# A graph network on one core: 44 gathered steps and 54 counted blocks in layer 0 (48 and 50 before), and counting one-hots made by one tensor-scalar a column

### What is the reference?

```python
h = jnp.maximum(_layernorm(x, axis=-1), 0.0)
x = x + _L0_gnn_ref(h, src, dst, 12500)       # layer 0
h = jnp.maximum(_layernorm(x, axis=-1), 0.0)
x = x + _L1_gnn_ref(h, edge_index, edge_type_65, ...)   # layers 1 and 2

def _L0_gnn_ref(src_emb, edge_src, edge_dst, n_dst):
    ...
    src_norm = jnp.clip(out_deg, 1.0) ** (-0.5)
    dst_norm = jnp.clip(in_deg, 1.0) ** (-0.5)
    h_src = src_emb * src_norm[:, None]
    msgs = h_src[edge_src]
    agg = jax.ops.segment_sum(msgs, edge_dst, num_segments=n_dst)
    return agg * dst_norm[:, None]

def _rgcn_conv(x, src, dst, edge_type, W_r, W_root, b):
    ...
    out = jnp.einsum('nrd,rdk->nk', mean, W_r)
    return out + x @ W_root + b
```

### Which lines change?

There are 44 gathered steps and 54 counted blocks in turns of two kinds: one with a gathered step and one with a counted block only. The loop body now holds ten turns, eight of them with a gathered step (`BODY`), and runs five times. One gathered and one counted block are finished after the last turn. The one-hots of a chunk are written by 16 tensor-scalars (8 of 128 columns, 8 of 100) with the node's number as an f32 scalar from memory, where two tensor-tensors compared bf16 copies of it, broadcast over eight columns. The numbers are kept as f32 without the pairs. The queue of stores (SP) and ACT follow the same turns as PE and DVE; their hunks are left out.

```diff
+Turn = namedtuple("Turn", "s m n u v y s_half n_half h_half loads gathers then")
...
     KR = K + 2
     KS = K - 3
 
-    Q = S // 2 - S // 2 % 2
+    BODY = (1, 0, 1, 1, 1, 1, 0, 1, 1, 1)
+    BG, BH = sum(BODY), len(BODY)
+    BODIES = (NBK - 5) // (BG + BH)
+    LEAVE = NBK - 3 - BODIES * (BG + BH)
+    LAST = LEAVE // 2 - (1 - LEAVE // 2 % 2)
+    Q = 1 + BODIES * BG + LAST
     NH = NBK - 1 - Q
+    ALONE = NH - 1 - BODIES * BH - LAST
     ND = P // 2
     CC = 8
     CHUNKS = ND // CC
...
-        node_lo = flat(rr)[:, 0:2 * D].bitcast(bf16).rearrange("p (v c b) -> p v c b", v=2, b=2)
-        node_hi = flat(rr)[:, 2 * D:4 * D].bitcast(bf16).rearrange("p (v c b) -> p v c b", v=2, b=2)
+        node_lo = flat(rr)[:, 0:2 * D].rearrange("p (v c) -> p v c", v=2)
+        node_hi = flat(rr)[:, 2 * D:4 * D].rearrange("p (v c) -> p v c", v=2)
...
+        def turns_from(i, s, m, kinds, then):
+
+            out = []
+            for k, gathers in enumerate(kinds):
+                n = s + m
+                out.append(Turn(s=i * BG + s, m=i * BH + m, n=i * (BG + BH) + n, u=s % 2, v=m % 2, y=n % 2,
+                                s_half=i * (BG // 2) + s // 2, n_half=i * ((BG + BH) // 2) + n // 2,
+                                h_half=i * ((BG + BH) // 2) + (n - 1) // 2, loads=i * (BH // 2) + (m + 1) // 2 + 1,
+                                gathers=gathers, then=kinds[k + 1] if k + 1 < len(kinds) else then))
+                s, m = s + gathers, m + 1
+            return out
+
+        def body_turns(i):
+            return turns_from(i, 1, 1, BODY, BODY[0])
+
+        FIRST = turns_from(0, 0, 0, (1,), BODY[0] if BODIES else 1)[0]
+        LEAVING = turns_from(0, 1 + BODIES * BG, 1 + BODIES * BH, (1,) + (0,) * ALONE + (1,) * (LAST - 1), 0)
+
+        def spread_root_at(n):
+
+            return 2 * n + 2
 
...
+                def pe_turn(now):
+                    s, m, n, gathers = now.s, now.m, now.n, now.gathers
+                    more, first = not isinstance(m, int) or m + 1 < NH, now is FIRST
                     if first:
                         for j in range(J - 1):
-                            add_tiles(s, u, j, half, 0, K)
+                            add_tiles(s, now.u, j, now.s_half, 0, K)
                         pe.wait_ge(part_ready, 4 * PARTS)
-                    more = gathers or Q + 1 < NH
-                    if not first:
-                        pe.wait_ge(y_read[0], s * (2 * YC) - YC + 1)
-                    count_chunk(s, 0)
-                    pe.wait_ge(applied_read, s + 1)
-                    turn_block(0, s, u)
+                    else:
+                        pe.wait_ge(y_read[0], n * YC - YC + 1)
+                    count_chunk(m, 0)
+                    pe.wait_ge(applied_read, m + 1)
+                    if gathers:
+                        turn_block(0, s, now.u)
                     for k in range(1, CHUNKS):
-                        count_chunk(s, k)
+                        count_chunk(m, k)
                         if k == 3 and not first:
-                            pe.wait_ge(hT_ready[0], s * 2 - 1)
-                            turn_h(0, s * 2 - 1)
-                        if k == 6:
+                            pe.wait_ge(hT_ready[0], n - 1)
+                            turn_h(0, n - 1)
+                        if k == 6 and gathers:
                             if not first:
-                                pe.wait_ge(hT_ready[0], s * 2)
-                            turn_h(0, s * 2)
+                                pe.wait_ge(hT_ready[0], n)
+                            turn_h(0, n)
                         if gathers and k <= 6 and not first:
-                            add_tiles(s, u, (k - 1) // 3, half, *THIRDS[(k - 1) % 3])
-                    pe.wait_ge(block_read[0], s + 2)
+                            add_tiles(s, now.u, (k - 1) // 3, now.s_half, *THIRDS[(k - 1) % 3])
+                    if gathers:
+                        pe.wait_ge(block_read[0], s + 2)
                     if more:
-                        turn_slots(s + 1)
-                    apply_with_y(s, ([] if first else [(s * 2 - 1, 1)]) + [(s * 2, 0)], more,
-                                 (s, u, J - 1, half, 0, K) if gathers else None)
+                        turn_slots(m + 1)
+                    ys = ([] if first else [(n - 1, 1 - now.y)]) + ([(n, now.y)] if gathers else [])
+                    apply_with_y(m, ys, more, (s, now.u, J - 1, now.s_half, 0, K) if gathers else None)
 
                 turn_slots(0)
                 pe.wait_ge(tr_read, 4 * TG)
-                both(0, 0, 0, True, True)
-                with pe.Fori(0, Q // 2 - 1) as i:
-                    for u in range(2):
-                        both(i * 2 + 1 + u, 1 - u, i + u, True)
-                both(Q - 1, 1, Q // 2 - 1, True)
-                both(Q, 0, Q // 2, False)
-                for m in range(Q + 1, NH):
-                    n = Q + m
-                    pe.wait_ge(y_read[0], n * YC + 1)
-                    for k in range(CHUNKS):
-                        count_chunk(m, k)
-                        if k == 3:
-                            pe.wait_ge(hT_ready[0], n)
-                            turn_h(0, n)
-                    pe.wait_ge(applied_read, m + 1)
-                    if m + 1 < NH:
-                        turn_slots(m + 1)
-                    apply_with_y(m, [(n, n % 2)], m + 1 < NH)
-                pe.wait_ge(hT_ready[0], Q + NH)
-                turn_h(0, Q + NH)
-                pe.wait_ge(hT_ready[0], Q + NH + 1)
-                for c in range(YC):
-                    transform_chunk(0, Q + NH, c, (Q + NH) % 2)
+                pe_turn(FIRST)
+                if BODIES:
+                    with pe.Fori(0, BODIES) as i:
+                        for now in body_turns(i):
+                            pe_turn(now)
+                for now in LEAVING:
+                    pe_turn(now)
+                n = Q + NH
+                pe.wait_ge(y_read[0], n * YC - YC + 1)
+                pe.wait_ge(applied_read, NH + 1)
+                turn_block(0, Q, 0)
+                for m in (n - 1, n):
+                    pe.wait_ge(hT_ready[0], m)
+                    turn_h(0, m)
+                    pe.wait_ge(hT_ready[0], m + 1)
+                    for c in range(YC):
+                        transform_chunk(0, m, c, m % 2)
 
...
-                step(V.tensor_copy(node_lo[:, v, :, :], slot_lo.unsqueeze(2).to_broadcast([P, D, 2])))
-                step(V.tensor_copy(node_hi[:, v, :, :], slot_hi.unsqueeze(2).to_broadcast([P, D, 2])))
+                step(V.tensor_copy(node_lo[:, v, :], slot_lo))
+                step(V.tensor_copy(node_hi[:, v, :], slot_hi))
 
             def chunk_onehots(m, v, k):
                 if k >= RING:
                     dve.wait_ge(hist_put, m * FILLS + 2 * (k - RING) + 2)
                 elif not isinstance(m, int) or m:
                     dve.wait_ge(hist_put, m * FILLS - FILLS + 2 * (k + CHUNKS - RING) + 2)
-                for to, of, n in ((lo_oh, node_lo, ND), (hi_oh, node_hi, NE // 2)):
-                    ins = V.tensor_tensor(
-                        to[k % RING].rearrange("p k (n b) -> p k n b", b=2),
-                        iota[:, 0:2 * n].rearrange("p (n b) -> p n b", b=2).unsqueeze(1).to_broadcast([P, CC, n, 2]),
-                        of[:, v, k * CC:(k + 1) * CC, :].unsqueeze(2).to_broadcast([P, CC, n, 2]), ALU.is_equal)
+                for c in range(CC):
+                    for to, of, n in ((lo_oh, node_lo, P), (hi_oh, node_hi, NE)):
+                        at = k * CC + c
+                        ins = V.tensor_scalar(to[k % RING][:, c, :], iota[:, 0:n], of[:, v, at:at + 1], None,
+                                              ALU.is_equal)
                 ins.then_inc(hist_oh_ready, 1)
...
+                def ahead(m, s, v, u, loads, gathers):
+
+                    match_slots(m, v, loads)
+                    split_slots(m, v)
                     if gathers:
-                        s_par[0] = par
-                        take_step(0, s, par)
+                        s_par[0] = u
+                        take_step(0, s, u)
                         make_onehot(0, s * J, 0)
                     for k in range(RING):
-                        chunk_onehots(s, par, k)
+                        chunk_onehots(m, v, k)
                     if gathers:
                         make_onehot(0, s * J + 1, 1)
                         make_onehot(0, s * J + 2, 2)
 
-                def both(s, par, loads, first=False, follows=True, gathers=True):
-                    root = var_root(s)
-                    if not first:
-                        take_counted(s - 1)
-                        add_to_x(s + Q, root - 1)
-                    chunk_onehots(s, par, RING)
-                    if not first:
-                        norm_x(s * 2 - 1, s + Q, root)
-                    take_gathered(s)
-                    ask_deg_root(edge_cnt[:, 2:3])
```

(177 more changed lines are left out.)

4 lines of the change are left out of this document (removed).

### What does the profiler show before the change?

One profiled execution on the slowest core, in us unless ns is written; L12 is line 12 of the kernel. 1 busy time (PEld: TensorE's weight loads), 2 busy tenths in 40 slices (PEclk: granted clock), 3 DMA queues, 4 the chain that ended last, 5 costly groups with the idle time before them and its releaser, 6 DMA issues.

```text
span 10938.9 us, 139773 instructions
## 1 busy us (share of the span) xinstructions
PE 4641.4 (42%) x38637; PEld 3418.2 (31%) x38637; DVE 5260.5 (48%) x19837; ACT 2377.7 (22%) x5994; POOL 8175.4 (75%) x8399
## 2 busy tenths in 40 slices
PE   5577777777544444444444444222222222222222
PEld 4455555555322222222222222222222222212222
DVE  9854444444577676676676666321222212212212
ACT  6755555555311111111111111000000000000000
POOL 6687777777477777777777777677777777777777
PEclk6788888888666666666666666555555555555555
DMA  3233333333444444444444444211111111111111
GB/s 81 53 113 120 121 119 119 119 121 121 146 149 141 141 143 144 145 141 141 150 141 141 146 144 141 62 28 28 28 28 28 28 28 28 28 28 28 28 28 39
DMA packets 487912, 1012.59 MB, mean 93 GB/s; under 512 B 193284, under 2 KB 238356, under 8 KB 487284
## 3 DMA queue, kind: packets, MB, share of 16 engines
q1 hardware_dynamic: 226100, 741.76, 18.4%
q0 software_dynamic: 261760, 270.20, 12.8%
HBM read 561.79 MB, written 452.87 MB: 93 GB/s over the span
## 4 chain that ended last, share of the span: by engine, by line
POOL 70%; issue 24%; DVE 3%; PE 1%; POOLq 1%; ACT 0%; DVEq 0%; DMA 0%; SPq 0%; ACTq 0%
POOL rows L764 43%; POOL w_parts L764 27%; DVE ystage L1426 2%; PE y_ps L1104 0%; PE block_ps L1189 0%; ACT scr L901 0%; POOLq L410 0%; POOLq L409 0%; DMA y_table<-ystage 0%; DVEq L1420 0%; SPq L434 0%; DVE scr L1549 0%; DVEq L1426 0%; POOLq L769 0%; DVE scr L1407 0%
## 5 line engine op out<-in xcount | busy, mean ns | idle before, releaser
L764 POOL DMA_INDIRECT rows<-y_table,idx_st x3234 | 3052.9, 944 | 1121.2 <-issue 1121.2
L764 POOL DMA_INDIRECT w_parts<-y_table,idx_st x3212 | 3032.0, 944 | 978.8 <-issue 978.8
L764 POOL DMA_INDIRECT rows<-h_table,idx_st x1584 | 1754.3, 1107 | 502.2 <-issue 501.9
L1532 DVE TENSOR_SCALAR rr<-rr 128x64 f32<-128x64 f32 x198 | 42.8, 216 | 4253.4 <-PE block_ps L1133 4253.4
L1294 PE MATMUL sums_ps<-onehot,rows 128*64 128x64 f32 x6468 | 761.3, 316 | 2684.8 <-DMA rows<-y_table,idx_st 2684.8
L1294 PE MATMUL sums_ps<-w_parts 128*64 128x64 f32 x6424 | 753.3, 315 | 2698.4 <-DMA w_parts<-y_table,idx_st 2698.4
L868 ACT ACTIVATE idx_st<-edges 128x11 int32 (+1 forms) x735 | 143.5, 210 | 6871.5 <-PE sums_ps L1294 4446.5
L1294 PEld LDWEIGHTS sums_ps<-onehot,rows 128*64 128x64 f32 x6468 | 712.1, 225 | 2761.5 <-issue 1352.7
L1294 PEld LDWEIGHTS sums_ps<-w_parts 128*64 128x64 f32 x6424 | 707.2, 225 | 2772.0 <-issue 2310.2
L892 ACT ACTIVATE ystage<-y_ps 128x512 f32<-128x512 f32 (+1 forms) x1782 | 1012.1, 568 | 968.5 <-PE y_ps L1104 814.0
L1471 DVE TENSOR_SCALAR_CACHE_REDUCE w_raw<-edges,step_key 128x384 bf16<-128x384 f32 x1568 | 850.5, 605 | 15.6 <-DVE step_key L1451 15.6
(11 more groups left out here) (219 smaller groups left out, 6713.8 us busy)
## 6 DMA issues: line engine op xcount, KB each, us to landing
y_table<-ystage SPq DMA_DIRECT2D x396, 768.0 KB, 3.7
edges<-key_row SPq DMA_DIRECT2D x198, 832.0 KB, 6.1
y_table<-ystage SPq DMA_DIRECT2D x198, 608.0 KB, 3.2
w_raw<-key_row SPq DMA_DIRECT2D x99, 832.0 KB, 6.9
rows<-y_table,idx_st POOLq DMA_INDIRECT x3234, 2.4
w_parts<-y_table,idx_st POOLq DMA_INDIRECT x3212, 2.4
rows<-h_table,idx_st POOLq DMA_INDIRECT x1584, 2.4
rr<-y_table SPq DMA_DIRECT2D x198, 64.0 KB, 1.8
```

The lines of the kernel that those rows point to most:

```text
L764: pool.indirect_dma_start(out=rows_of(l, u)[:, j, k, 0:D], out_offset=None, in_=table, in_offset=bass.IndirectOffsetOnAxis(ap=idx_of(l, u, ...
```

### How long did it take before?

| what | value |
|---|---|
| median of 3 runs | 10943.0 us (10941.56 to 10944.51) |
| the profiled execution, and its span | 10940.73 us, 10938.9 us |
| layer 0: first and last gather of it start | 507.1 us, 2742.9 us |
| its 1584 gathers on POOL: busy, idle before | 1754.3 us, 502.2 us, nearly all "issue" |
| first gather of layer 1 | about 2854 us |
| 1800.0 to 1900.0 and alike: POOL busy | 78% |
| 2000 to 2600 us: PE, DVE, ACT busy | 450.3, 287.7, 325.3 of 600 us |
| turns with both kinds: apart in time | 46.3 us |
| the first turn after them, with no gathered tiles | 36.6 us |

### What was expected?

POOL's gathers bounded layer 0 before; afterwards PE's turn, with DVE in front, would. 44 x 41.7 + 10 x 32 = 2155 us against 2290 us, minus 135 us, some 10 us given back: 10820 us, range 10715 to 10975 us.

### What happened to the run time?

New time over old: 0.993, so faster.

The changed kernel took 10864.0 us (median of 8 runs, 10858.15 to 10874.03), the kernel before 10942.3 us: a ratio of 0.993, 95% interval 0.9919 to 0.994, or 78 us less. The profiled execution of the kernel after took 10876.49 us, 2.5 us above the slowest of those 8, so the times inside it add up to less than 78 us.

The account below looks back on a forecast made before the run.

Parts of the forecast that it names:

- POOL's gathers pace layer 0, and the tensor-tensors hold them off: Layer 0: POOL's gathers take 47.0 us a gathered step, about 5 us of it from the counting one-hots as tensor-tensors.
- Narrow tensor-scalars do not hold POOL off: Layer 0's counting one-hots: the new form should free POOL, as a gather beneath eleven tensor-scalars took 0.95 us.
- the strongest rival: Layer 0: narrow bf16 tensor-scalars block POOL 11 to 13 us a turn, kernel about 11130 us; slower given 0.17 overall.
- Sixteen of them cost 2.1 to 2.7 us: DVE, one chunk's counting one-hots: 16 tensor-scalars at 0.13 to 0.17 us each take 2.1 to 2.7 us, replacing 1.1 us.
- Turns of 41.7 and 32 us: Layer 0, kernel after: a turn with both kinds takes 41.7 us, one that only counts 32 us.
- 48 x 46.3 + 36.6 + 30.5 us before: Layer 0, kernel before: its turns were summed to 2290 us, against 2155 us after.
- 10 us come back at the end: End of layer 0: some 10 us of the gain are lost, as two blocks are finished after the last count.
- the four steps that leave POOL: Layer 0: four of the 48 gathered steps, at 47.0 us of POOL each, leave POOL altogether.

### Why was the prediction right, and where its sum was off?

**The outcome and its cause.** 10820 us were forecast (10715 to 10975), 10864 us were measured. The kernel became 78 us faster because POOL, whose gathers set the pace of layer 0, is no longer held off by DVE: with tensor-tensors as counting one-hots one gather in each turn took about 5 us instead of 0.94 us, with tensor-scalars none took over 1.04 us between 900 and 2500 us. A turn with both kinds took 46 us before and takes 42 us now. The tensor-scalars alone, in the turns of before, made the kernel 174 us faster (10769.4 us).

**Only 78 us are left, since the two parts get in each other's way.** The 44/54 turns alone, with the tensor-tensors kept, took 10797.0 us, 147 us less; both parts together took 10864.0 us, and a plain sum of the two gains would be 321 us less. Put on top of the turns, the tensor-scalars cost 67 us. Fewer gathered steps pay while POOL sets the pace at 46 us a step. Once a turn lasts 42 us because of DVE and PE, each gathered step moved away saves one turn of 42 us, and the counted blocks need more turns without one, of 32 us: 44 x 42 + 10 x 32 = 2168 us against 48 x 42 + 39 + 31 = 2086 us. Measured from the first taking of counted sums to the last, it is 2130.1 us against 2040.4 us. That is the main part of the 95 us by which the whole change is slower than its one-hots alone.

POOL's own limit is close behind: with the tensor-scalars alone, 33 gathers of 0.957 us with 0.30 us before each are 41.5 us of a turn of 41.9 us. So the steps moved away are not lost once DVE is quicker. The two fastest kernels of all have the 44/54 turns and part of the one-hots as tensor-tensors again: 10739.9 us with the 100-wide ones, 10736.5 us with all of those that are made between the start of a turn and its apply. Their turns with a gathered step take 39.7 and 38.9 us, less than the 41.3 us that 33 gathers at 1.25 us need; POOL catches up in the turns without one. What the 48/50 turns would give with these one-hots no run shows.

**Step by step.**

- "POOL's gathers pace layer 0, and the tensor-tensors hold them off": right. The mean gather between 900 and 2500 us fell from 1092 to 956 ns, and POOL waited 282.1 us there for PE, before not at all.
- "Narrow tensor-scalars do not hold POOL off": right, and its opposite was the strongest rival, at 11130 us. A row of 49 tensor-scalars over 7.88 us let every gather through in 1.00 us or less. The doubt was that a long row of narrow bf16 tensor-scalars might act as eight tensor-tensors do; no more of that showed than gathers of 0.96 us on the average in place of 0.94 us.
- "Sixteen of them cost 2.1 to 2.7 us": right, at the upper end, 2.63 us, 0.16 us from one to the next.
- "Turns of 41.7 and 32 us": close, 42.0 and 32.3 us on the average. What sets the long ones is DVE's time between the start of a turn and its apply: with tensor-tensors in those four chunks only, the kernel took 10736.5 us with turns of 38.9 us; with tensor-scalars in those four only and tensor-tensors in the rest, 10866.4 us with turns of 42.2 us, at the same DVE work a turn. Between 900 and 2500 us the apply began 17.4 us into a long turn in the first of the two and 19.9 us into it in the second, as in the change. The apply itself took 21.5 against 22.2 us, at a mean granted clock of 1.00 against 0.96. One such turn of the change: PE waited 1.14 us for the last one-hots and 0.45 us for the slots, and from 1714.6 to 1718.0 us, as the apply began, the granted clock was 0.50, the level of 1.2 GHz. The forecast had no term for that. In the short turns of the change DVE is busy for 30.4 us and has no idle time before it takes the sums, so there it sets the 32.3 us; PE has ended the apply 0.9 us before.
- "48 x 46.3 + 36.6 + 30.5 us before": too much. From the first taking of counted sums to the last, 2223.9 us passed in 49 intervals, about 45.9 us a full turn; the sum's figures give 47 x 46.3 + 67.1 = 2243 us. For the kernel after they give 2113 us where 2130.1 us passed. Here 36 us of the forecast gain were never there.
- "10 us come back at the end": right, 11.3 us.
- Left out of the sum: the stretch up to the first taking of counted sums grew by 16.3 us, where the sum had its one turn 4.6 us shorter. The first gather of layer 0 starts 6.6 us later (513.7 against 507.1 us). The other 9.7 us are of the first turn, in which DVE is hardly ever idle: its first four chunks alone take 10.2 us instead of 4.4 us. With the tensor-scalars alone the stretch grew by 10.3 us, with the turns alone by 7.2 us.

The time is 44 us above the forecast and inside its range; the terms that were off all lie on one side. What the forecast did not ask is whether either part would be better without the other. It counted the four steps that leave POOL among the reasons for the gain, and after the first part POOL was no longer what counted.

**Two statements of the Trainium skill.** The page "SBUF — State Buffer", section "Who interferes with whom", says that a DVE instruction with two SBUF inputs contends with a GpSimd instruction that reads SBUF. The traces agree that such instructions hold a gather: one that started as eight such tensor-tensors began took 5.02 us and ended 0.8 us after the last of them. That it is held at a read port no run shows. The same section says that tensor_scalar, when its operands meet certain conditions, can enter modes that take the shared ports and can then contend as well. Here gathers beneath rows of narrow tensor-scalars, 0.16 us apart, took 0.96 us on the average and 1.04 us at most between 900 and 2500 us; which mode these ran in no run shows.

### What carries over to other kernels?

Before moving work away from the engine that sets the pace, ask whether the other half of the change already dethrones it; two changes that each remove the same limit do not add, and here either one alone was faster than both. Before dropping one, look for a form of the other that spares the new limit: with such a form the two together were the fastest. Judge a DVE instruction not by its own time alone but also by what it keeps GpSimd from, and place the slower form where DVE has slack (here beneath the apply, in the turns with a gathered step) and the quicker form where the next engine waits for it.

### What did the runs show of the hardware that was not expected?

- Tensor-tensors that follow each other closely can hold an indirect DMA on GpSimd to the end of the whole row, and the same row can do it for one instruction only. Eight of them between the one-hots of gathered tiles held one gather to their end, 4.1 to 5.3 us in place of 0.94 us. The same eight, at the same spacing of 0.5 to 0.6 us but without such one-hots in front, held each gather that met them for one tensor-tensor, 1.14 to 1.43 us. Rows of two and of six also held for one only, 1.47 us at most. What makes the difference no run shows.
- A single tensor-tensor of 0.57 us between tensor-scalars held a gather for some 0.4 us (1.32 us), and the tensor-scalars behind it did not prolong that.
- A tensor-scalar with its number in memory took 0.16 us from start to start, whether it wrote 128 or 100 bf16 columns or 64 f32 ones (22 in 3.71 us). At such widths the count of instructions is what costs.
